# Gate of the top-2 stage: weights held in the array, 512 tokens moving, and another order at the end of attention

## The diff under test

- **Gate.** `gate_w` is padded to 32 columns and becomes the stationary operand; the 512 tokens of a block move past it. The logits come out with experts on partitions, four blocks in the four groups of 32 partitions of one PSUM bank (bank 2 for blocks 0 to 3, bank 5 for 4 to 7). For each half, DVE copies the bank to `xn` (`gate_rows`), PE transposes it back in four pieces (`gate_back`), and DVE copies 8 of every 32 columns to `lg` (`gate_logits`), which `best` reads.
- **End of attention.** The variance of the first 24 tiles moves from step 32 to step 36, its square root behind the last exponential, the norm blocks inside the pipeline are 3 and not 6 (NORMS_HIDDEN), the other five follow behind it. `gate_block` is in the pipeline twice and not three times.
- `qb_scaled` is made by DVE ahead of the attention, not by ACT.

```diff
-        gw = sb("gw", [P, EXPERTS_D])
+        gw = sb("gw", [P, GATE_ROWS])                  # GATE_ROWS = 32
...
+            def early_variance(t):
+                if t == TILES - 1:
+                    dve.wait_ge(c_st, early.stop)
+                    variance(early, d_var, 1e-5)
             def early_norm(t):
-                if t == early.stop - 1:
-                    dve.wait_ge(c_st, early.stop)
-                    variance(early, d_var, 1e-5)
-                first = early.stop + 1
-                if t == first:
+                if t == TILES - NORMS_HIDDEN:
                     inverse_root(early, d_sqrt, 1)
-                if first <= t < first + EARLY_D:
-                    norm_block(t - first)
+                if t >= TILES - NORMS_HIDDEN:
+                    norm_block(t - (TILES - NORMS_HIDDEN))
-                                   (tile_stats, 9), (early_norm, 9)])
+                                   (early_variance, 5), (tile_stats, 9), (early_norm, 8)])
             dve.wait_ge(c_st, TILES)
             variance(late, d_var, 1e-5)
-            inverse_root(late, d_sqrt, 2)
-            for n in range(EARLY_D, BLOCKS):
+            for n in range(NORMS_HIDDEN, BLOCKS):
+                if n == EARLY_D:
+                    inverse_root(late, d_sqrt, 2)
                 norm_block(n)
...
-            dve.wait_ge(d_log, BLOCKS)
+            def gate_rows(h):
+                dve.wait_ge(d_log, (4, BLOCKS + 1)[h])
+                nc.vector.tensor_copy(xn[:, h]..., psum[:, (2, 5)[h], :]).then_inc(d_rows, 1)
+            def gate_logits(h):
+                dve.wait_ge(d_log, (BLOCKS - 1, BLOCKS + 2)[h])
+                return nc.vector.tensor_copy(lg[:, 16 * h:16 * h + 16, :]..., psum[:, 6 + h, :]...)
+            gate_rows(0)
+            gate_logits(0)
+            gate_rows(1)
+            link(gate_logits(1))
...
 ACT
-                                   (exponent, 5), (evac_prob, 6), (early_block, 6)])
-            for n in range(1, BLOCKS):
-                if n == EARLY_D - 1:
+                                   (steady_exponent, 5), (evac_prob, 6), (last_exponent, 5)])
+            for n in range(BLOCKS):
+                if n == NORMS_HIDDEN:
                     late_root()
                 evac_block(n)
...
 PE
-                    for k in range(4):
-                        t = 4 * (n - 1) + k
-                        ins = nc.tensor.matmul(psum[:, 2, EXPERTS_D * t:EXPERTS_D * (t + 1)],
-                                               xt[:, (n - 1) % 2, P * k:P * (k + 1)], gw[:], start=True, stop=True)
-                    ins.then_inc(d_log, 1)
+                    rows = slice(GATE_ROWS * (m % 4), GATE_ROWS * (m % 4 + 1))
+                    nc.tensor.matmul(psum[rows, (2, 5)[m // 4], :], gw[:], xt[:, m % 2, :], start=True,
+                                     stop=True).then_inc(d_log, 1)
+            def gate_back(h):
+                pe.wait_ge(d_rows, h + 1)
+                for k in range(4):
+                    ins = transpose(psum[:, 6 + h, P * k:P * (k + 1)], xn[:, h, k, :])
+                ins.then_inc(d_log, 1)
-            for n in range(3, BLOCKS + 1):
+            for n in range(2, BLOCKS + 1):
                 gate_block(n)
+                if n == BLOCKS - 2:
+                    gate_back(0)
+            gate_back(1)
```

More of the change, by code:

```diff
@@ L37 @@
 EXPERTS_D, FF_D = 8, 384
+GATE_ROWS = 32
 CHUNKS_D = FF_D // P
@@ L41 @@
 EARLY_D = 6
+NORMS_HIDDEN = 3
 TILES_D = PAIRS // P + EXPERTS_D
@@ L379, in metaformer @@
         (c_sum, c_rel, c_one, c_xn, c_tr, c_xt, c_qkv, c_q, c_k, c_v, c_s, c_sb, c_mx, c_sub, c_exp, c_pt,
-         c_pe, c_av, c_o, c_res, c_va, c_vb, c_qb, c_rs) = (sem(f"c_{s}") for s in (
+         c_pe, c_av, c_o, c_res, c_va, c_vb, c_rs) = (sem(f"c_{s}") for s in (
              "sum", "rel", "one", "xn", "tr", "xt", "qkv", "q", "k", "v", "s", "sb", "mx", "sub", "exp",
-             "pt", "pe", "av", "o", "res", "va", "vb", "qb", "rs"))
+             "pt", "pe", "av", "o", "res", "va", "vb", "rs"))
         (d_xn, d_tr, d_xt, d_log, d_dm, d_ex, d_sel, d_pre, d_map, d_inv, d_idx) = (
@@ L388, in metaformer @@
         c_st = sem("c_st")
+        d_rows = sem("d_rows")
         f_scaled = sem("f_scaled")
@@ L866, in heads @@
                 return ap.rearrange("p (h j) -> p h j", j=WIN)
+            nc.vector.tensor_scalar(qb_scaled[:], qkb[:, 0:1], SCALE, None, ALU.mult).then_inc(c_rel, 1)
             for w in range(2):
@@ L874, in _ @@
                                       C("half").unsqueeze(1).to_broadcast([P, 16, 2])).then_inc(c_one, 1)
-            dve.wait_ge(c_rel, 2)
+            dve.wait_ge(c_rel, 3)
             def chunk(c):
@@ L953, in norm_block, with early_norm @@
                 ins.then_inc(d_xn, 1)
-            def early_norm(t):
-                if t == early.stop - 1:
+            def early_variance(t):
+                if t == TILES - 1:
                     dve.wait_ge(c_st, early.stop)
                     variance(early, d_var, 1e-5)
-                first = early.stop + 1
-                if t == first:
+            def early_norm(t):
+                if t == TILES - NORMS_HIDDEN:
                     inverse_root(early, d_sqrt, 1)
-                if first <= t < first + EARLY_D:
-                    norm_block(t - first)
+                if t >= TILES - NORMS_HIDDEN:
+                    norm_block(t - (TILES - NORMS_HIDDEN))
             short_pipeline(TILES, [(normalize, 8), (add_bias, 4), (find_peak, 4), (keys, 2), (later_chunks, 0),
-                                   (tile_stats, 9), (early_norm, 9)])
+                                   (early_variance, 5), (tile_stats, 9), (early_norm, 8)])
             dve.wait_ge(c_st, TILES)
             variance(late, d_var, 1e-5)
-            inverse_root(late, d_sqrt, 2)
-            for n in range(EARLY_D, BLOCKS):
+            for n in range(NORMS_HIDDEN, BLOCKS):
+                if n == EARLY_D:
+                    inverse_root(late, d_sqrt, 2)
                 norm_block(n)
@@ L985, in _ @@
             first, second = pick[:, 0], pick[:, 1]
-            logits_d = psum[:, 2, 0:TILES * EXPERTS_D].rearrange("p (t e) -> p t e", e=EXPERTS_D)
             nc.vector.tensor_scalar(before_b[:], C("tri"), -1.0, None, ALU.add)
@@ L991, in _ @@
             nc.vector.memset(ones_b[:], 1.0)
-            dve.wait_ge(d_log, BLOCKS)
+            def gate_rows(h):
+                dve.wait_ge(d_log, (4, BLOCKS + 1)[h])
+                nc.vector.tensor_copy(xn[:, h].rearrange("p k n -> p (k n)"), psum[:, (2, 5)[h], :]).then_inc(d_rows, 1)
+            def gate_logits(h):
+                dve.wait_ge(d_log, (BLOCKS - 1, BLOCKS + 2)[h])
+                return nc.vector.tensor_copy(
+                    lg[:, 16 * h:16 * h + 16, :].rearrange("p (n k) e -> p n k e", k=4),
+                    psum[:, 6 + h, :].rearrange("p (k n e) -> p n k e", k=4, n=4)[:, :, :, 0:EXPERTS_D])
+            gate_rows(0)
+            gate_logits(0)
+            gate_rows(1)
+            link(gate_logits(1))
             def best(of, top_of, onehot):
@@ L999, in best @@
                 link(nc.vector.tensor_tensor(onehot, rank8, wide(rank[:]), ALU.is_equal))
-            best(logits_d, peak1, first)
-            link(nc.vector.scalar_tensor_tensor(lg[:], first, -3.0e38, logits_d, ALU.mult, ALU.add))
+            best(lg[:], peak1, first)
+            link(nc.vector.scalar_tensor_tensor(lg[:], first, -3.0e38, lg[:], ALU.mult, ALU.add))
             best(lg[:], peak2, second)
@@ L1191, in _ @@
             chunk_root(0)
-            nc.scalar.mul(qb_scaled[:], qkb[:, 0:1], SCALE).then_inc(c_qb, 1)
-            act.wait_ge(c_qb, 1)
+            act.wait_ge(c_rel, 1)
             def norm_tile(t):
@@ L1235, in evac_block, with steady_exponent, last_exponent @@
                 nc.scalar.copy(xt[:, n % 2, :], psum[:, 3 + n % 2, :]).then_inc(d_xt, 1)
-            def early_block(t):
-                if t == 4 * EARLY_D + 3:
+            def steady_exponent(t):
+                if t < TILES - 1:
+                    exponent(t)
+            def last_exponent(t):
+                if t == TILES - 1:
+                    exponent(t)
                     act.wait_ge(d_var, 1)
@@ L1242, in early_block @@
                                          ACT.Sqrt).then_inc(d_sqrt, 1)
-                if t == TILES - 1:
-                    evac_block(0)
             def late_root():
@@ L1540, in gate_block @@
                 if n > 0:
+                    m = n - 1
                     pe.wait_ge(d_xt, 2 + n)
-                    for k in range(4):
-                        t = 4 * (n - 1) + k
-                        ins = nc.tensor.matmul(psum[:, 2, EXPERTS_D * t:EXPERTS_D * (t + 1)],
-                                               xt[:, (n - 1) % 2, P * k:P * (k + 1)], gw[:], start=True, stop=True)
-                    ins.then_inc(d_log, 1)
+                    rows = slice(GATE_ROWS * (m % 4), GATE_ROWS * (m % 4 + 1))
```

(15 more changed lines are left out.)

## What the kernel has to compute

```python
x = x + _L1_conv_ref(_ln_c(x), qkv_w, qkv_b, bias_table)     # attention, 16 heads of 8, windows of 64
t = _to_tokens(x)
t = t + _L1_ffn_ref(_ln_t(t), gate_w, w1, w3, w2)

def _L1_ffn_ref(x, gate_w, w1, w3, w2):
    xf = x.reshape(-1, D)
    gate_logits = xf @ gate_w.T                               # (4096,128) @ (128,8)
    weights, indices = jax.lax.top_k(gate_logits, 2)
    weights = jax.nn.softmax(weights, axis=-1)
    ...   # each token through its two experts: silu(x w1) * (x w3) times w2, weighted and summed
```

## The kernel as it stood

| | us |
|---|---|
| median of 3 runs | 778.28 |
| lowest, highest | 776.01, 778.66 |
| the profiled execution's own time | 781.1 |
| its span, first to last instruction | 779.3 |

### Profiler output for the unedited kernel

The page is one execution under the profiler, slowest core; times in us unless marked ns, Lnnn a source line. Parts: engine busy times, 40 slices in busy tenths (PEclk is TensorE's granted clock), DMA queues, the critical chain, the costliest instruction groups (busy, mean ns, idle before and its releaser), DMA issues.

```text
span 779.3 us, 12795 instructions
## 1 busy us (share of the span) xinstructions
PE 526.4 (68%) x4449; PEld 419.5 (54%) x4449; DVE 389.9 (50%) x1030; ACT 346.9 (45%) x731; POOL 350.3 (45%) x343
## 2 busy tenths in 40 slices
PE   4999732215394755059999989756787878878750
PEld 2445531211153634037777768745787877867750
DVE  5365657788520112398999998582111111111117
ACT  1112135534331121037777773305665756666645
POOL 2000000000268887347888873005666666667630
PEclk9999855556787687558999995556998989999985
DMA  9701146000045463720000002343111111111129
GB/s 302 317 27 28 40 86 162 0 0 0 17 125 116 95 143 35 177 49 2 3 3 3 3 2 69 82 101 106 45 45 41 42 42 45 41 42 48 39 70 284
DMA packets 65245, 56.05 MB, mean 72 GB/s; under 512 B 10176, under 2 KB 59200, under 8 KB 65056
## 3 DMA queue, kind: packets, MB, share of 16 engines
q1 hardware_dynamic: 49904, 38.46, 17.3%
q0 software_dynamic: 10688, 14.04, 8.2%
q10 hardware_dynamic: 4592, 2.75, 1.3%
HBM read 35.38 MB, written 19.86 MB: 71 GB/s over the span
## 4 chain that ended last, share of the span: by engine, by line
PE 37%; POOL 16%; DVE 15%; issue 14%; ACT 9%; DMA 5%; another core or an unknown queue 3%; ACTq 1%; POOLq 0%; DVEq 0%; SPq 0%
PE psum L1605 8%; PE psum L1342 7%; POOL arena L553 6%; PE psum L1611 6%; PE psum L1621 5%; PE psum L1321 4%; ACT arena_b L1272 2%; POOL scratch L499 2%; ACT arena_b L1157 2%; POOL v_x L543 2%; POOL y_even L509 2%; POOL x_tok L536 2%; POOL x_tok L560 2%; ACT arena_b L1155 1%
## 5 line engine op out<-in xcount | busy, mean ns | idle before, releaser
L1082 DVE TENSOR_TENSOR arena<-arena,psum 128x384 f32<-128x384 f32 x71 | 39.3, 554 | 182.6 <-PE psum L1611 86.3
L499 POOL DMA_INDIRECT scratch<-table,idx x32 | 33.7, 1054 | 210.6 <-DVE idx_w L839 201.1
L576 POOL DMA_INDIRECT arena<-normed,gather_i x71 | 73.8, 1040 | 63.7 <-DVE gather_i L1058 41.9
L584 POOL DMA_INDIRECT results<-arena,dest_i x71 | 72.9, 1026 | 58.8 <-ACT arena L1294 45.4
L1605 PE MATMUL psum<-arena,arena_b 128*128 128x128 f32 x426 | 72.6, 312 | 38.7 <-ACT arena_b L1272 25.3
L1605 PEld LDWEIGHTS psum<-arena,arena_b 128*128 128x128 f32 x426 | 60.0, 213 | 45.7 <-ACT arena_b L1272 29.2
L553 POOL TENSOR_TENSOR arena<-arena,peak 128x1024 f32<-128x1024 f32 x32 | 60.9, 1903 | 30.2 <-DVE peak L927 30.2
L1272 ACT COPY arena_b<-w_sb 128x768 f32 x71 | 58.7, 826 | 23.9 <-issue 23.9
L1342 PE MATMUL psum<-scratch,conv_sb 128*128 128x512 f32 x144 | 65.0, 606 | 0.0
L1611 PE MATMUL psum<-arena,arena_b 128*128 128x128 f32 x426 | 65.0, 293 | 0.0
L1321 PE MATMUL psum<-cst,arena 128*128 128x128 f32 x327 | 58.4, 295 | 8.1 <-DMA arena<-normed,gather_i 6.9
(11 more groups left out here) (249 smaller groups left out, 1125.4 us busy)
## 6 DMA issues: line engine op xcount, KB each, us to landing
arena<-in_w_down_dram SPq DMA_DIRECT2D x8, 768.0 KB
w_sb<-in_w_dram SPq DMA_DIRECT2D x3, 1536.0 KB, 12.8
x_tok<-in_x_dram SPq DMA_DIRECT2D x4, 512.0 KB, 8.0
y_odd<-zeros SPq DMA_DIRECT2D x4, 512.0 KB
table<-xn SPq DMA_DIRECT2D x8, 256.0 KB, 2.3
y_even<-x_tok SPq DMA_DIRECT2D x16, 128.0 KB
extra<-y_odd ACTq DMA_DIRECT2D x4, 512.0 KB, 11.7
x_tok<-y_even SPq DMA_DIRECT2D x4, 512.0 KB, 10.6
```

What stands on the lines that cost most here:

```text
L499: nc.gpsimd.indirect_dma_start(out=rows_b[:, e // 4 % 4, e % 4, :], out_offset=None, in_=table[:, :], in_offset=bass.IndirectOffsetOnAxis( ...
L576: nc.gpsimd.indirect_dma_start(out=rows_d[:, t % ROWS_D, :], out_offset=None, in_=normed[:, :], in_offset=bass.IndirectOffsetOnAxis(ap=gat ...
L584: nc.gpsimd.indirect_dma_start(out=results[:, :], out_offset=bass.IndirectOffsetOnAxis(ap=dest_i[:, t:t + 1], axis=0), in_=yx_d[:, t % OUT ...
L1082: nc.vector.tensor_tensor(act_d[:, b, :], silu_d[:, b, :], psum[:, 4 + b, 0:FF_D], ALU.mult).then_inc(e_act, 1)
```

## A guess before measuring

The bound was the chain between attention and expert loop, through PE's last gate matmuls, then DVE to `gather_i`. 5.6 us at `best` plus 0.6 at the gathers, 6.2 off 778.28, gave 772.1 us; range 770 to 774.3.

## On the chip

The kernel now needs 0.91% less time.

| | before | after |
|---|---|---|
| median, us (9 runs each, side by side) | 778.36 | 771.43 |
| lowest, highest, us | 775.57, 782.26 | 769.8, 773.6 |
| ratio after / before | | 0.9909 [0.9885, 0.9932] |
| the profiled execution: own time, span, us | 781.1, 779.3 | 773.47, 771.7 |

The change takes 6.9 us off (the interval is 5.3 to 9.0), against 6.2 forecast, and 771.43 against 772.1. A second comparison on another occasion gave 0.9912 [0.9873, 0.9952].

The account below looks back on a forecast made before the run.

Parts of the forecast that it names:

- Last statistics 5.7 earlier: End of attention: the last statistics would end at 480.8 against 486.54, 5.7 us earlier.
- the bound of 6.4: End of attention: the upper bound on the earlier last statistics, 6.4 us if PE is at full clock there.
- The rival in which PE sets these steps: End of attention: PE at 1.2 GHz sets the last steps, last statistics only 3 us earlier, 774.8 us; chance 0.20.
- Last statistics to `best` in 14.3: Gate behind attention: from the last statistics at 480.8 to `best` at 495.1, with full clock from about 484.
- PE waits half a us for DVE's tables at `gate_back(0)`: Gate: PE reaches `gate_back(0)` at 489.7, DVE's tables and first copy are done at 490.2, so PE waits.
- Gathers 0.6, up to 1.5: Behind `best`: an earlier reload of `x_tok` shortens the wait for first gathered rows; 0.6 us taken, bounded by 1.52.
- The gate stays at 1.2 GHz: Rival in the gate: the new work does not bring the clock up, PE sets the end, 779.2 us; chance 0.15.
- The whole gate runs at half clock: Old gate: PE was said to run at 0.50 (1.2 GHz) throughout, never idle.
- The seam counts in full: Between attention and expert loop: the chain has no gap, so 5.6 us at `best` plus 0.6 reach the total.
- the rise at 482: Before's profile: the clock returned to 1.00 at 482 behind mostly transposes, taken as a sign that they raise it.

Follow-up runs that it names:

- the repeated one: The changed kernel profiled and timed once more, unchanged, beside later runs: 771.16 us.
- e1: Kernel before with only the new order at the end of attention, gate as before: 0.9948 of before, 775.02 us against 779.57.
- e5: Kernel before with the reload of `x_tok` held back until the first gathers are in: one execution 774.05 us (before 778.69).
- e3: e1 with each gate block transposed twice: 1.0028 of before, 5.5 us above e1 in the median.
- e9: e1 with 48 transposes of the identity in a row on PE ahead of gate block 2: one run, 774.59 us (before 780.01).

## Review

### Why the prediction was right, point by point

- **Last statistics 5.7 earlier**: 6.9 by the zero. That is 1.2 more, and above the bound of 6.4. Up to the exponential of the last tile the sum held to 0.3; most of the rest is the clock: I took 1.91 for the last transposes, at half clock, and they took 1.09, since after kept the full clock until 470.4, where before it fell at 464.0. The rival in which PE sets these steps did not come.
- **Last statistics to `best` in 14.3**: 14.4. The prices held: 0.91 at full clock and 1.83 at half for a block's new matmul (1.04 and 1.91 in rows that stand alone, 1.79 for two blocks in a row), full clock behind two blocks at half, and no second table load. By trace time the full clock came at 480.6 and not at 484; 2.6 of these 3.4 lie in the earlier start of the whole stretch.
- **PE waits half a us for DVE's tables at `gate_back(0)`**: wrong. PE was last there, by 0.8 us (486.04 against 486.80), so the tables were hidden after all. That the sum came out is luck: PE's work took the time that I gave to DVE's.
- **Gathers 0.6, up to 1.5**: 1.6 in the first profile, 0.1 in the repeated one. The reload's lead decides, as the table above shows, and in after it lies where 2.5 us of lead change 1.5 us of delay.
- **The gate stays at 1.2 GHz** (the slower rival): it did not in the new gate. It is what happens to the old gate with the new order (e1), and cost 2.9 there at `best`.
- **"The whole gate runs at half clock"**: too broad a reading of one profile. The first gate matmuls, at 482.32, ran at full clock, and in e5 most of the same gate did.
- **The seam counts in full**: 8.3 at the seam in the first profile, 7.0 in the repeated one (`best` at +37.0, and 0.1 at the gathers); 6.9 in the medians. But both are counted from one profile of before; with the `best` of e5 they are 5.2 and 3.9. So the seam carries the gain, and that it does so to the microsecond is not shown. A median 0.7 from the forecast is closer than these parts warrant.

The part of the argument that was weaker than it looked is the one on transposes. I inferred from the rise at 482 that they raise the clock; e3 shows a mixture with twice the transposes that stays at half, and only e9, in one trace, shows the transposes by themselves to raise it.

### What to carry to other kernels

Of two edits at one seam, each can give less alone than on top of the other, because it ends at a wait that the other removes: time them together and apart, and read the waits. Where the clock at a seam differs between executions of the same code, one profile of each kernel does not give the gain there: take a second one of the kernel before. Where PE is full and yet at half clock, look at what kind of work brought the clock up elsewhere in the same trace, and let that kind come first; what stands behind it may hold it. A large transfer that is off every path still has a price when a small one that everybody waits for is issued a few us behind it: move it well ahead, or behind.

### What the runs showed of the hardware

- PE at 1.2 GHz with no idle time at all, for 16 us (e1, 479 to 495) and 20 us (e3, 480 to 500), in float32 matmuls of 8 moving columns mixed with transposes; the same matmuls at 2.4 GHz for 8 us once 48 transposes in a row had raised it (e9). Mixed with the weighing of values as well, they lost the full clock at 484.7 without idle time in one execution (before) and kept it until 486.9 in another of the same code (e5).
- A block's float32 matmul with 32 stationary columns costs what one with 128 costs: 0.45 us an instruction of 512 columns at full clock.
- The delay of an indirect gather behind a bulk load fell with the load's lead: 8.0 us at 2.7, 6.4 at 4.2, 4.77 from 6.9 on. The first rows came 10.6 to 10.7 behind the load's issue, or 4.77 behind their index, whichever was later.
- On DVE a subtraction of 128x24 took 1.44 us while POOL ran its own (466.13; 1.15 before, at 457.81); both ended 0.06 to 0.07 behind POOL's. A later row of the same size, with POOL done, took 0.18 (468.98). The variance is not cheaper in its new place.
